# Graph attention on one core: a group's mask, scores and table are made one turn earlier

## The chip, the cores and the metric

One core of one Trainium2 chip runs the kernel. The metric is device microseconds (us) of one launch, the median of three runs.

## The reference

12,500 nodes of 128 numbers, 200,000 edges. Two layers follow each other; the change lies in the second, an attention over the edges that end in a node:

```python
a = concatenate([h[src], h[dst], emb_rel[edge_type]], axis=1) @ attn_fc_w.T
e = leaky_relu(a @ attn_fc2_w.T)
m = segment_max(e, dst)
ex = exp(e - m[dst])
alpha = ex / segment_sum(ex, dst)
node_repr = segment_sum(alpha * h[src], dst) + h @ loop_weight
```

A score e is a sum of three numbers (one of the source node, one of the target node, one of the relation) through a leaky ReLU.

## The kernel before

The kernel has stages: constants, loading, a sort of the edges by target, the first layer (messages, sums), a stage of products between the layers, `stage_attention` (lines 1552 to 1923) and `stage_out`. Only `stage_attention` is touched.

The edges stand sorted by target in 1,664 items of 128 edges; the targets of an item all lie in one tile of 128 nodes. 16 items are a group (`S`), so there are 104 groups (`GS`), and each engine has a function `one(g, r, i)` that issues its work in the turn of group g. `over` calls it for steps of four groups (`RING`, r is the place in the ring): step 0 is written out, then a hardware loop runs steps 1 to 25. A group goes through these stations:

- SP loads the targets of a group, spread over all partitions (`wide`, L1634).
- ACT copies the row numbers of a group (`put`, `g_place`, L1842). POOL gathers 16 times 128 source rows with their score into a ring of four groups (`gather`, `g_rows`, L1646). It waits for `places`, and for `summed`, the sums that free the slot.
- DVE makes the mask of the targets (`masks`, `g_mine`, L1689) and then the scores of the edges split into three bf16 parts (`scores`, L1699 to L1703), which needs the gathered rows.
- PE turns the parts (`turn`, `g_ps_t`, L1785). ACT makes the opposite of the mask (`miss`, `g_other`, L1850), copies the turned parts (`keep`, `g_table`, L1856) and the parts of the nodes' own scores (L1860).
- PE spreads the table over the mask in four quarters (`values`, L1793 and L1795, 4 x 4 items); DVE takes each quarter's maximum (`top_of`, `g_top`, L1707).
- DVE scans these to running maxima and makes the shrink factors' exponents (`runs`, L1714 to L1725). PE brings the maxima to the edges (`expand`, L1805). ACT takes the exponential (`shrinks`, L1866).
- DVE makes exponents of the edges' weights (`weighs`, L1730 to L1735), ACT the weights (`exps`, L1872 and L1874).
- In the next turn ACT makes for each of the 16 items a matrix of weights (`matrices`: `g_away` L1880, then `g_member` L1885), PE multiplies it with the rows (`sums`, L1815, four PSUM banks), and DVE adds the product to the accumulator of its tile (`adds`, L1747), whose number it loads first (`homes`).

So a turn holds the first half of group g and the second half of group g - 1, interleaved by hand. DVE's order in a turn, before the change, is: masks(g), scores(g), homes, adds 0 to 2 of g - 1, then each quarter's maximum with one add (3 to 6), runs(g), adds 7 to 11, weighs(g), adds 12 to 15. ACT's is: put(g + 2), matrices 0 to 4 of g - 1, miss(g), keep(g), matrices 5 to 15, shrinks(g), exps(g). PE's is: turn(g), sum 4 of g - 1, quarter 0, sums 5 and 6, quarter 1, sum 7, quarter 2, sum 8, quarter 3, sums 9 and 10, expand(g), sums 11 to 15, sums 0 to 3 of g.

Each small DVE operation that feeds the next is waited for by a count in the semaphore `link` (`chain`). Items are numbered j = 0 to 15 within a group, and "member 4" is the matrix of item 4.

Of the kernel before, what the change touches and what calls it, by code (L numbers as in the profile page):

```python
# [20 lines left out]
ALU = mybir.AluOpType  # L21
# [4 lines left out]
NODES, D = 12500, 128  # L26
# [26 lines left out]
SLOPE = 0.01  # L53
# [6 lines left out]
S = 16  # L60
# [14 lines left out]
def repeat(eng, count, step):  # L75

    step(0)
    with eng.Fori(1, count) as i:
        step(i)
# [1474 lines left out]
def stage_attention(nc, k):  # L1554


    with ExitStack() as ctx:
        c = Core(nc, ctx, clears=True)
        RING, SLOTS, BANKS = 4, 8, 4
        GS = ITEMS // S  # L1560
# [49 lines left out]
        turns = c.sem("g_turns")  # L1610
        block = ctx.enter_context(nc.Block())
        dsts = k.item_dst_d.rearrange("(g t) e -> g (t e)", t=S)
        READY, PER = 18, 15

        def items(g):
            return bass.ds(g * S, S)

        def over(eng, one):
            def step(i):
                for r in range(RING):  # L1620
                    one(RING * i + r, r, i)
            repeat(eng, STEPS, step)

        def before(g, r, i):

            return g - 1, (r - 1) % RING, i if r else i - 1
# [24 lines left out]
        def _(dve):  # L1651
# [38 lines left out]

            def chain(g, at, op):
                op.then_inc(link, 1)
                dve.wait_ge(link, READY + PER * g + at)

            def scores(g, r, i):
                s = r % 2
                dve.wait_ge(row_in[r], 16 * S * (i + 1))
                a = edge[:, s, :, 0]
                chain(g, 1, dve.tensor_tensor(a, rows[:, r, :, D + 1], k.z_type[:, items(g)], ALU.add))  # L1699
                chain(g, 2, dve.tensor_copy(parts[:, s, :, 0], a))  # L1700
                chain(g, 3, dve.tensor_tensor(left[:], a, parts[:, s, :, 0], ALU.subtract))
                chain(g, 4, dve.tensor_copy(parts[:, s, :, 1], left[:]))
                dve.tensor_tensor(parts[:, s, :, 2], left[:], parts[:, s, :, 1], ALU.subtract).then_inc(parted, 1)  # L1703

            def top_of(g, q):
# [4 lines left out]
            def runs(g, r, i):  # L1710
                s = r % 2
                dve.wait_ge(topped, QUAD * (g + 1))
                first = isinstance(g, int) and g == 0
                chain(g, 5, dve.tensor_tensor_scan(run[:, s], gap[:, items(g)], top[:],  # L1714
                                                   LOW if first else run[:, 1 - s, S - 1:S], ALU.add, ALU.max))
                chain(g, 6, dve.tensor_copy(run_parts[:, s, :, 0], run[:, s]))
                chain(g, 7, dve.tensor_tensor(run_left[:], run[:, s], run_parts[:, s, :, 0], ALU.subtract))
                chain(g, 8, dve.tensor_copy(run_parts[:, s, :, 1], run_left[:]))
                dve.tensor_tensor(run_parts[:, s, :, 2], run_left[:], run_parts[:, s, :, 1], ALU.subtract).then_inc(ran, 1)
                chain(g, 9, dve.tensor_tensor(sloped[:], run[:, s], own[:, items(g)], ALU.add))  # L1720
                chain(g, 10, dve.tensor_copy(peak[:, s, 0:1], peak[:, 1 - s, S:S + 1]))
                chain(g, 11, dve.scalar_tensor_tensor(peak[:, s, 1:S + 1], sloped[:], SLOPE, sloped[:], ALU.mult, ALU.max))
                wait(dve, shrunk, g - 1)
                chain(g, 12, dve.tensor_tensor(drop[:, s], peak[:, s, 0:S], gap[:, items(g)], ALU.add))
                dve.tensor_tensor(drop[:, s], drop[:, s], peak[:, s, 1:S + 1], ALU.subtract).then_inc(dropped, 1)  # L1725

            def weighs(g, r, i):
# [22 lines left out]
            def one(g, r, i):  # L1750
                then = not (isinstance(g, int) and g == 0)
                old, o = g - 1, (r - 1) % RING
                masks(g, r, i)
                scores(g, r, i)
                if then:
                    tiles = homes(old)
                    adds(old, o, tiles, 0, 3)
                for q in range(QUAD):
                    top_of(g, q)
                    if then:  # L1760
                        adds(old, o, tiles, 3 + q, 4 + q)
                runs(g, r, i)
                if then:
                    adds(old, o, tiles, 7, 12)
                weighs(g, r, i)
                if then:
                    adds(old, o, tiles, 12, S)
            over(dve, one)
            adds(GS - 1, RING - 1, homes(GS - 1), 0, S)

        @block.tensor
        def _(pe):
            pe.transpose(ps_t[0:TILES, 0:P], k.node_scores[:, 1, :], k.ident[:]).then_inc(turned0, 1)
            pe.wait_ge(copied0, 1)
            pe.wait_ge(hot, 1)
            for a in range(0, ITEMS, 512):
                m = min(512, ITEMS - a)
                pe.matmul(ps[:, a // 512, 0:m], scores_t[:], tile_hot[:, a:a + m], start=True, stop=True).then_inc(spread0, 1)
            pe.wait_ge(ones, 1)
            pe.wait_ge(owned, 1)  # L1780

            def turn(g, r, i):
                pe.wait_ge(parted, g + 1)
                wait(pe, tabled, g)
                pe.matmul(ps_t[0:3 * S, 0:P], parts[:, r % 2].rearrange("p t n -> p (t n)"), k.identb[:],  # L1785
                          start=True, stop=True).then_inc(turned, 1)

            def values(g, r, i, q):
                s = r % 2
                pe.wait_ge(tabled, g + 1)  # L1790
                pe.wait_ge(others, g + 1)
                wait(pe, topped, QUAD * g + q - 1)
                pe.matmul(ps_v[:, q % 2], k.identb[:], other[:, s, q * 512:(q + 1) * 512], start=True, stop=False)  # L1793
                for t in range(QUAD):
                    mm = pe.matmul(ps_v[:, q % 2, t * P:(t + 1) * P], pick[:, QUAD * q + t], table[:, s],  # L1795
                                   start=False, stop=(t == QUAD - 1))
                mm.then_inc(spread, 1)

            def expand(g, r, i):
                s = r % 2  # L1800
                pe.wait_ge(ran, g + 1)
                pe.wait_ge(owned, g + 2)
                wait(pe, weighed, g)
                for j in range(S):
                    mm = pe.matmul(ps_e[:, 6 * j:6 * (j + 1)], mine[:, s, j * P:(j + 1) * P], run_parts[:, s, j],  # L1805
                                   start=True, stop=True)
                mm.then_inc(expanded, 1)

            def sums(g, r, i, a, b):
                pe.wait_ge(row_in[r], 16 * S * (i + 1))  # L1810
                for j in range(a, b):
                    it = g * S + j
                    pe.wait_ge(members, it + 1)
                    wait(pe, added, it - BANKS + 1 if not isinstance(g, int) or it >= BANKS else 0)
                    pe.matmul(ps[:, j % BANKS, 0:D + 1], member[:, j % SLOTS], rows[:, r, j, 0:D + 1],  # L1815
                              start=True, stop=True).then_inc(summed, 1)

            def one(g, r, i):
                then = not (isinstance(g, int) and g == 0)
                turn(g, r, i)  # L1820
                for q, (a, b) in enumerate(((4, 5), (5, 7), (7, 8), (8, 9))):
                    if then:
                        sums(*before(g, r, i), a, b)
                    values(g, r, i, q)
                if then:
                    sums(*before(g, r, i), 9, 11)
                expand(g, r, i)
                if then:
                    sums(*before(g, r, i), 11, S)
                sums(g, r, i, 0, BANKS)  # L1830
            over(pe, one)
            sums(GS - 1, RING - 1, STEPS - 1, BANKS, S)

        @block.scalar
        def _(act):
            act.wait_ge(turned0, 1)
            act.copy(scores_t[:], ps_t[0:TILES, 0:P]).then_inc(copied0, 1)

            def put(g, r):
                if not (isinstance(g, int) and g < RING):  # L1840
                    act.wait_ge(summed, S * (g - RING + 1))
                act.copy(place[:, r], k.place_col[:, items(g)]).then_inc(places, 1)  # L1842

            def miss(g, r, i):
# [40 lines left out]
                    act.activation(member[:, j % SLOTS], away[:, j % 2], ACT.Relu, scale=minus[:, s, j:j + 1],  # L1885
                                   bias=weight[:, s, j:j + 1]).then_inc(members, 1)

            put(0, 0)
            put(1, 1)

            def one(g, r, i):
                then = not (isinstance(g, int) and g == 0)
                put(g + 2, (r + 2) % RING)
                if then:
                    matrices(*before(g, r, i), 0, 5)
                miss(g, r, i)
                keep(g, r, i)
                if then:
                    matrices(*before(g, r, i), 5, S)
                shrinks(g, r, i)  # L1900
                exps(g, r, i)
            over(act, one)
            matrices(GS - 1, RING - 1, STEPS - 1, 0, S)
# [152 lines left out]
```

## Time and profile before

| | us |
|---|---|
| median of 3 runs (lowest, highest) | 5182.68 (5175.19, 5184.73) |
| the profiled execution | 5207.29 |
| its span, first to last instruction | 5205.7 |
| first gather of the attention stage | at 2914.09 |
| last gather of the attention stage | at 5091.52 |
| last exponential of weights (L1872) | at 5131.41 |
| first operation of the stage after it | at 5148.63 |

The page of the profile has the engines' busy times, the span in 40 slices, the DMA queues, the chain that ended last and the costliest groups of instructions. The chain of this kernel breaks off in the last stage, so the attention stage is read from the timeline: in it each line has its start and duration in us, the engine, the line of the code, the tiles written and read, and in brackets how long the engine sat idle before it and what ended that. "issue" is idle time with no releaser in the profile. The attention loop takes the last 43% of the span.

### The profile page before, as it was taken

How to read it: one execution, taken by the hardware profiler on the slowest of the kernel's cores; microseconds unless marked ns; L12 is line 12 of the kernel's file. 1: busy time of each engine (PE TensorE's matmuls, PEld its weight loads, DVE VectorE, ACT ScalarE, POOL GpSimd, SP SyncE). 2: the span in 40 equal slices, each digit the busy share in tenths (PEclk: the TensorE clock that was granted, in tenths of full speed). 3: DMA queues.
4: the chain of work that ended last, by engine and by line, in shares of the span. 5: the costliest groups of instructions: out<-in, count | busy, mean ns of one | idle time of the engine just before them, and what ended most of it. 6: DMA issues, size and time to landing. Idle time of an engine off the chain costs nothing. (4 is left out here: it accounts for less than half of the span.)

```text
span 5205.7 us, 114388 instructions
## 1 busy us (share of the span) xinstructions
PE 3672.9 (71%) x23652; PEld 2753.4 (53%) x23757; DVE 3334.5 (64%) x10133; ACT 2664.3 (51%) x6780; POOL 3522.0 (68%) x3736
## 2 busy tenths in 40 slices
PE   1386667788778878886765477777777777777774
PEld 1265555666666666665664344444444444444442
DVE  6276557888787878887346555555555555555555
ACT  0141113444444434443762277777777777777774
POOL 2177777777777777777860477777777777777770
PEclk8598888999999999999996655555555555555555
DMA  4786437876787656665654533333333333333334
GB/s 117 143 195 150 101 95 178 209 190 168 186 207 199 173 161 171 168 167 149 183 162 112 113 78 77 78 81 75 76 75 76 75 76 79 75 75 76 75 77 108
DMA packets 581960, 654.34 MB, mean 126 GB/s; under 512 B 95392, under 2 KB 513047, under 8 KB 581621
## 3 DMA queue, kind: packets, MB, share of 16 engines
q1 hardware_dynamic: 395183, 391.56, 30.8%
q0 software_dynamic: 109344, 227.28, 17.2%
q10 hardware_dynamic: 77094, 32.50, 2.6%
q14 instruction: 311, 2.55, 0.2%
q8 instruction: 28, 0.46, 0.0%
HBM read 459.58 MB, written 191.43 MB: 125 GB/s over the span
## 5 line engine op out<-in xcount | busy, mean ns | idle before, releaser
L1210 POOL DMA_INDIRECT message_rows<-m_rows,m_place x1664 | 1686.7, 1014 | 565.6 <-issue 467.8
L1646 POOL DMA_INDIRECT g_rows<-h_rows,g_place x1664 | 1595.2, 959 | 584.7 <-issue 407.2
L1815 PE MATMUL g_ps<-g_rows,g_member 128*128 128x129 f32 x3328 | 1200.7, 495 | 427.6 <-ACT g_member L1885 231.0
L1815 PEld LDWEIGHTS g_ps<-g_rows,g_member 128*128 128x128 f32 x3328 | 833.1, 311 | 719.3 <-issue 333.1
L1119 ACT COPY m_rows<-m_ps_rows 128x512 f32<-128x512 f32 x416 | 243.5, 585 | 1367.8 <-DMA message_rows<-m_rows,m_place 962.9
L1885 ACT ACTIVATE g_member<-g_away,g_weight,g_minus 128x128 f32<-128x128 f32 x1664 | 820.0, 493 | 60.4
L1747 DVE SCALAR_TENSOR_TENSOR acc<-acc,g_shrink,g_ps 128x129 f32 x1664 | 577.9, 347 | 362.6 <-DVE acc L1747 196.2
L1056 PE MATMUL m_ps_sum<-m_back,m_match 128*128 128x128 f32 x4992 | 664.0, 283 | 110.9 <-DVE sum_rows L939 51.8
L1056 PEld LDWEIGHTS m_ps_sum<-m_back,m_match 128*128 128x128 f32 x4992 | 595.7, 193 | 138.3 <-DVE sum_rows L939 75.3
L1880 ACT ACTIVATE g_away<-iota,dst_cols 128x128 f32<-128x128 f32 x1664 | 644.4, 387 | 0.0
L1040 PE MATMUL m_ps_rows<-node_rows,m_member 128*128 x3328 | 517.5, 303 | 148.9 <-issue 136.0
L939 DVE TENSOR_TENSOR sum_rows<-sum_rows,m_ps_sum 128x128 f32 x1248 | 357.7, 287 | 337.6 <-PE m_ps_sum L1056 120.6
L1707 DVE TENSOR_REDUCE g_top<-g_ps_v 128x4 f32<-128x512 f32 x416 | 287.8, 692 | 440.8 <-PE g_ps_v L1795 407.6
L1040 PEld LDWEIGHTS m_ps_rows<-node_rows,m_member 128*128 128x128 f32 x3328 | 438.6, 206 | 201.0 <-issue 200.5
L1127 ACT ACTIVATE m_match<-iota,m_back 128x128 f32<-128x128 f32 x1248 | 409.6, 393 | 71.0 <-PE m_ps_sum L1056 68.1
L1025 PE MATMUL m_ps_both<-base,ident 128*128 128x392 f32 x832 | 412.3, 580 | 0.0
L1020 PE MATMUL m_ps_count<-m_hot,allb 128*128 128x98 bf16 x1664 | 149.1, 214 | 300.2 <-DVE m_hot L899 265.2
L1795 PE MATMUL g_ps_v<-g_table,g_pick 48*128 48x128 bf16 x1664 | 252.0, 305 | 100.4 <-ACT g_table L1856 77.7
L909 DVE TENSOR_TENSOR m_chosen<-m_hot,m_ps_both 128x456 f32<-128x456 bf16 x416 | 260.6, 627 | 40.3 <-PE m_ps_both L1030 38.9
L1020 PEld LDWEIGHTS m_ps_count<-m_hot,allb 128*128 128x128 bf16 x1664 | 93.6, 101 | 357.3 <-issue 244.8
L1795 PEld LDWEIGHTS g_ps_v<-g_table,g_pick 48*128 48x128 bf16 x1664 | 141.9, 127 | 240.8 <-issue 240.8
L895 DVE TENSOR_SCALAR m_member<-m_wide,iota_p 128x512 f32<-128x512 bf16 x416 | 207.4, 499 | 89.7 <-DMA m_high<-item_high 67.8
(283 smaller groups left out, 4753.3 us busy)
## 6 DMA issues: line engine op xcount, KB each, us to landing
m_back<-message_rows SPq DMA_DIRECT2D x416, 387.0 KB
m_wide<-item_dst SPq DMA_DIRECT2D x416, 128.0 KB
g_wide<-item_dst SPq DMA_DIRECT2D x104, 512.0 KB
message_rows<-zero SPq DMA_DIRECT2D x350, 129.0 KB, 8.2
m_high<-item_high SPq DMA_DIRECT2D x416, 87.0 KB
message_rows<-m_rows,m_place POOLq DMA_INDIRECT x1664
g_rows<-h_rows,g_place POOLq DMA_INDIRECT x1664
p_pre<-pre_rows SPq DMA_DIRECT2D x14, 448.0 KB, 3.9
```

The costliest lines, as they stand in the source:

```text
L939: dve.tensor_tensor(mine, mine, total[:, s, q], ALU.add).then_inc(added, 1)
L1025: pe.matmul(rank, k.ident[:], bc(k.base[:, s].unsqueeze(1), [P, W, TILES]), start=True, stop=False)
L1040: mm = pe.matmul(ps_rows[:, s, t, :], member[:, s, t, :], k.u[:, bass.ds(tiles[t], 1), :].squeeze(1), start=True, stop=True)
L1056: mm = pe.matmul(total[:, r % 2, q], match[:, r % 2, 2 * q + j], chunks[:, r, 2 * q + j, 0:D], start=(j == 0), stop=(j == 1))
L1127: op = act.activation(match[:, r % 2, n], k.iota[:], ACT.Abs, scale=-1.0, bias=chunks[:, r, n, D:D + 1])
L1210: pool.indirect_dma_start(k.table_d[:], bass.IndirectOffsetOnAxis(place[:, r, t:t + 1], 0), rows[:, r, t, :], None).then_inc(landed[r], 16)
L1646: pool.indirect_dma_start(rows[:, r, j, 1:D + 2], None, k.h1_d[:], bass.IndirectOffsetOnAxis(place[:, r, j:j + 1], 0)).then_inc(row_in[r], 16)
L1747: dve.scalar_tensor_tensor(acc, acc, shrink[:, r % 2, j:j + 1], ps[:, j % BANKS, 0:D + 1], ALU.mult, ALU.add).then_inc(added, 1)
L1795: mm = pe.matmul(ps_v[:, q % 2, t * P:(t + 1) * P], pick[:, QUAD * q + t], table[:, s], start=False, stop=(t == QUAD - 1))
L1815: pe.matmul(ps[:, j % BANKS, 0:D + 1], member[:, j % SLOTS], rows[:, r, j, 0:D + 1], start=True, stop=True).then_inc(summed, 1)
L1880: act.activation(away[:, j % 2], k.iota[:], ACT.Abs, scale=-1.0, bias=k.dst_col[:, bass.ds(it, 1)]).then_inc(distances, 1)
L1885: act.activation(member[:, j % SLOTS], away[:, j % 2], ACT.Relu, scale=minus[:, s, j:j + 1], bias=weight[:, s, j:j + 1]).then_inc(members, 1)
```

## The change

Every engine does the first part of a group in the turn before its own. On DVE, masks and scores of group g + 1 stand behind runs(g) and ahead of adds 7 to 11. On PE, turn(g + 1) stands between expand(g) and sums 11 to 15 of g - 1. On ACT, all 16 matrices of g - 1 are made in one piece, and miss(g + 1) and keep(g + 1) stand between shrinks(g) and exps(g). The row numbers are put three groups ahead instead of two, and the copy waits for the landed rows of the ring slot's last user (`row_in`) instead of its sums. The first group's parts stand ahead of the loop; the last step of four groups is written out behind the loop, since its last group has no successor. The counts in `link` are renumbered.

```diff
--- before.py
+++ after.py
@@ -1610,7 +1610,7 @@
         turns = c.sem("g_turns")
         block = ctx.enter_context(nc.Block())
         dsts = k.item_dst_d.rearrange("(g t) e -> g (t e)", t=S)
-        READY, PER = 18, 15
+        READY, FIRST, PER = 18, 4, 15
 
         def items(g):
             return bass.ds(g * S, S)
@@ -1619,7 +1619,15 @@
             def step(i):
                 for r in range(RING):
                     one(RING * i + r, r, i)
-            repeat(eng, STEPS, step)
+            repeat(eng, STEPS - 1, step)
+            step(STEPS - 1)
+
+        def after(g, r, i):
+
+            return g + 1, (r + 1) % RING, i if r < RING - 1 else i + 1
+
+        def last(g):
+            return isinstance(g, int) and g == GS - 1
 
         def before(g, r, i):
 
@@ -1690,16 +1698,22 @@
 
             def chain(g, at, op):
                 op.then_inc(link, 1)
-                dve.wait_ge(link, READY + PER * g + at)
+                dve.wait_ge(link, READY + FIRST + PER * g + (at - FIRST if last(g) and at > 12 else at))
+
+            def chain_scores(g, at, op):
+                if isinstance(g, int) and g == 0:
+                    chain(0, at - FIRST, op)
+                else:
+                    chain(g - 1, 8 + at, op)
 
             def scores(g, r, i):
                 s = r % 2
                 dve.wait_ge(row_in[r], 16 * S * (i + 1))
                 a = edge[:, s, :, 0]
-                chain(g, 1, dve.tensor_tensor(a, rows[:, r, :, D + 1], k.z_type[:, items(g)], ALU.add))
...
                 dve.tensor_tensor(parts[:, s, :, 2], left[:], parts[:, s, :, 1], ALU.subtract).then_inc(parted, 1)
 
             def top_of(g, q):
@@ -1711,17 +1725,17 @@
                 s = r % 2
                 dve.wait_ge(topped, QUAD * (g + 1))
                 first = isinstance(g, int) and g == 0
-                chain(g, 5, dve.tensor_tensor_scan(run[:, s], gap[:, items(g)], top[:],
+                chain(g, 1, dve.tensor_tensor_scan(run[:, s], gap[:, items(g)], top[:],
                                                    LOW if first else run[:, 1 - s, S - 1:S], ALU.add, ALU.max))
...
                 dve.tensor_tensor(drop[:, s], drop[:, s], peak[:, s, 1:S + 1], ALU.subtract).then_inc(dropped, 1)
 
             def weighs(g, r, i):
@@ -1750,8 +1764,6 @@
             def one(g, r, i):
                 then = not (isinstance(g, int) and g == 0)
                 old, o = g - 1, (r - 1) % RING
-                masks(g, r, i)
-                scores(g, r, i)
                 if then:
                     tiles = homes(old)
                     adds(old, o, tiles, 0, 3)
@@ -1760,11 +1772,16 @@
                     if then:
                         adds(old, o, tiles, 3 + q, 4 + q)
                 runs(g, r, i)
+                if not last(g):
+                    masks(*after(g, r, i))
+                    scores(*after(g, r, i))
                 if then:
                     adds(old, o, tiles, 7, 12)
                 weighs(g, r, i)
                 if then:
                     adds(old, o, tiles, 12, S)
+            masks(0, 0, 0)
+            scores(0, 0, 0)
             over(dve, one)
             adds(GS - 1, RING - 1, homes(GS - 1), 0, S)
 
@@ -1817,7 +1834,6 @@
 
             def one(g, r, i):
                 then = not (isinstance(g, int) and g == 0)
-                turn(g, r, i)
                 for q, (a, b) in enumerate(((4, 5), (5, 7), (7, 8), (8, 9))):
                     if then:
                         sums(*before(g, r, i), a, b)
@@ -1825,9 +1841,12 @@
                 if then:
                     sums(*before(g, r, i), 9, 11)
                 expand(g, r, i)
+                if not last(g):
+                    turn(*after(g, r, i))
                 if then:
                     sums(*before(g, r, i), 11, S)
                 sums(g, r, i, 0, BANKS)
+            turn(0, 0, 0)
             over(pe, one)
             sums(GS - 1, RING - 1, STEPS - 1, BANKS, S)
 
@@ -1836,9 +1855,8 @@
             act.wait_ge(turned0, 1)
             act.copy(scores_t[:], ps_t[0:TILES, 0:P]).then_inc(copied0, 1)
 
-            def put(g, r):
-                if not (isinstance(g, int) and g < RING):
-                    act.wait_ge(summed, S * (g - RING + 1))
+            def put(g, r, turn):
+                wait(act, row_in[r], 16 * S * turn)
                 act.copy(place[:, r], k.place_col[:, items(g)]).then_inc(places, 1)
 
             def miss(g, r, i):
@@ -1885,19 +1903,21 @@
                     act.activation(member[:, j % SLOTS], away[:, j % 2], ACT.Relu, scale=minus[:, s, j:j + 1],
                                    bias=weight[:, s, j:j + 1]).then_inc(members, 1)
 
-            put(0, 0)
-            put(1, 1)
+            for r in range(RING - 1):
+                put(r, r, 0)
+            miss(0, 0, 0)
+            keep(0, 0, 0)
 
             def one(g, r, i):
                 then = not (isinstance(g, int) and g == 0)
-                put(g + 2, (r + 2) % RING)
+                if not isinstance(g, int) or g + RING - 1 < GS:
+                    put(g + RING - 1, (r + RING - 1) % RING, i if r == 0 else i + 1)
                 if then:
-                    matrices(*before(g, r, i), 0, 5)
-                miss(g, r, i)
-                keep(g, r, i)
-                if then:
-                    matrices(*before(g, r, i), 5, S)
+                    matrices(*before(g, r, i), 0, S)
                 shrinks(g, r, i)
+                if not last(g):
+                    miss(*after(g, r, i))
+                    keep(*after(g, r, i))
                 exps(g, r, i)
             over(act, one)
             matrices(GS - 1, RING - 1, STEPS - 1, 0, S)
```

## Rows read from the trace of the kernel before

**Rows 1.** Busy times (x count) by engine, clock, DMA; groups by line: masks

```profile
2957.00:5131.40 2174.40, 1601.55 (x7004) 1049.25 (x7107) 1241.18 (x4116) 1601.79 (x4015) 1560.50 (x1637) 0.50 0.32 75
...
L1689 DVE TENSOR_SCALAR g_mine<-g_wide,iota_p 128x2048 bf16<-128x2048 bf16 x103 | 82.7, 803 | 73.2 <-issue 73.1
```

**Rows 2.** Timeline of ACT, line L1872: start us, us, engine, line; idle before and releaser in brackets

```profile
2956.49 0.22 ACT L1872 ACTIVATE g_weight<-g_weigh 128x16 f32<-128x16 f32 x1 [0.61 <-DVE g_weigh L1735]
...
2980.97 0.22 ACT L1872 ACTIVATE g_weight<-g_weigh 128x16 f32<-128x16 f32 x1 [3.22 <-DVE g_weigh L1735]
...
4033.80 0.22 ACT L1872 ACTIVATE g_weight<-g_weigh 128x16 f32<-128x16 f32 x1 [3.32 <-DVE g_weigh L1735]
...
4057.09 0.22 ACT L1872 ACTIVATE g_weight<-g_weigh 128x16 f32<-128x16 f32 x1 [3.31 <-DVE g_weigh L1735]
...
4077.30 0.22 ACT L1872 ACTIVATE g_weight<-g_weigh 128x16 f32<-128x16 f32 x1 [3.31 <-DVE g_weigh L1735]
...
5131.41 0.21 ACT L1872 ACTIVATE g_weight<-g_weigh 128x16 f32<-128x16 f32 x1 [3.32 <-DVE g_weigh L1735]
```

**Rows 3.** Timeline of POOL: first gathers of groups 2 and 29

```profile
2963.23 0.94 POOL L1646 DMA_INDIRECT g_rows<-h_rows,g_place  x1 [0.30 <-issue]
...
3508.68 1.34 POOL L1646 DMA_INDIRECT g_rows<-h_rows,g_place  x1 [0.30 <-issue]
```

**Rows 4.** Timeline of ACT and PE in the turn that starts at 4057.09

```profile
4058.00 0.49 ACT L1885 ACTIVATE g_member<-g_away,g_weight,g_minus 128x128 f32<-128x128 f32 x1
...
4058.62 3.18 PE L1815 MATMUL g_ps<-g_rows,g_member 128*128 128x129 f32 x8 [1.47 <-ACT g_member L1885]
...
4061.27 0.49 ACT L1885 ACTIVATE g_member<-g_away,g_weight,g_minus 128x128 f32<-128x128 f32 x1
4061.67 1.99 ACT L1850 ACTIVATE g_other<-g_mine,g_low 128x2048 bf16<-128x2048 bf16 x1
...
4067.33 0.80 PE L1815 MATMUL g_ps<-g_rows,g_member 128*128 128x129 f32 x2
```

**Rows 5.** Timeline of DVE in the same turn

```profile
4058.86 0.35 DVE L1747 SCALAR_TENSOR_TENSOR acc<-acc,g_shrink,g_ps 128x129 f32 x1 [0.21 <-DVE acc L1747]
4059.13 0.88 DVE L1689 TENSOR_SCALAR g_mine<-g_wide,iota_p 128x2048 bf16<-128x2048 bf16 x1
...
4060.86 0.19 DVE L1703 TENSOR_TENSOR g_parts<-g_left,g_parts 128x16 bf16<-128x16 f32 x1
4062.37 0.35 DVE L1747 SCALAR_TENSOR_TENSOR acc<-acc,g_shrink,g_ps 128x129 f32 x1 [1.32 <-PE g_ps L1815]
...
4065.12 0.69 DVE L1707 TENSOR_REDUCE g_top<-g_ps_v 128x4 f32<-128x512 f32 x1 [1.27 <-PE g_ps_v L1795]
...
4069.13 0.69 DVE L1707 TENSOR_REDUCE g_top<-g_ps_v 128x4 f32<-128x512 f32 x1 [0.74 <-PE g_ps_v L1795]
...
4071.69 0.24 DVE L1714 TENSOR_TENSOR_SCAN g_run<-g_gap,g_run,g_top 128x16 f32<-128x16 f32 x1
...
4073.56 0.17 DVE L1725 TENSOR_TENSOR g_drop<-g_drop,g_peak 128x16 f32<-128x16 f32 x1
4073.85 0.35 DVE L1747 SCALAR_TENSOR_TENSOR acc<-acc,g_shrink,g_ps 128x129 f32 x1
```

**Rows 6.** Timeline of ACT and DVE in the turn that starts at 4033.80

```profile
4037.17 0.20 ACT L1842 COPY g_place<-place_cols 128x16 int32 x1 [2.91 <-issue]
...
4041.39 1.99 ACT L1850 ACTIVATE g_other<-g_mine,g_low 128x2048 bf16<-128x2048 bf16 x1
...
4044.83 0.69 DVE L1707 TENSOR_REDUCE g_top<-g_ps_v 128x4 f32<-128x512 f32 x1 [1.25 <-PE g_ps_v L1795]
```

**Rows 7.** Timeline of DVE and POOL in the first two turns

```profile
2955.43 0.20 DVE L1725 TENSOR_TENSOR g_drop<-g_drop,g_peak 128x16 f32<-128x16 f32 x1
...
2961.98 0.94 POOL L1646 DMA_INDIRECT g_rows<-h_rows,g_place  x1 [0.30 <-issue]
...
2964.61 0.19 DVE L1699 TENSOR_TENSOR g_edge<-g_rows,z_type 128x16 f32<-128x16 f32 x1 [7.49 <-DMA g_rows<-h_rows,g_place]
```

More of the change, by code:

```diff
@@ L1698, in scores @@
                 a = edge[:, s, :, 0]
-                chain(g, 1, dve.tensor_tensor(a, rows[:, r, :, D + 1], k.z_type[:, items(g)], ALU.add))
-                chain(g, 2, dve.tensor_copy(parts[:, s, :, 0], a))
-                chain(g, 3, dve.tensor_tensor(left[:], a, parts[:, s, :, 0], ALU.subtract))
-                chain(g, 4, dve.tensor_copy(parts[:, s, :, 1], left[:]))
+                chain_scores(g, 1, dve.tensor_tensor(a, rows[:, r, :, D + 1], k.z_type[:, items(g)], ALU.add))
+                chain_scores(g, 2, dve.tensor_copy(parts[:, s, :, 0], a))
+                chain_scores(g, 3, dve.tensor_tensor(left[:], a, parts[:, s, :, 0], ALU.subtract))
+                chain_scores(g, 4, dve.tensor_copy(parts[:, s, :, 1], left[:]))
                 dve.tensor_tensor(parts[:, s, :, 2], left[:], parts[:, s, :, 1], ALU.subtract).then_inc(parted, 1)
@@ L1713, in runs @@
                 first = isinstance(g, int) and g == 0
-                chain(g, 5, dve.tensor_tensor_scan(run[:, s], gap[:, items(g)], top[:],
+                chain(g, 1, dve.tensor_tensor_scan(run[:, s], gap[:, items(g)], top[:],
                                                    LOW if first else run[:, 1 - s, S - 1:S], ALU.add, ALU.max))
-                chain(g, 6, dve.tensor_copy(run_parts[:, s, :, 0], run[:, s]))
-                chain(g, 7, dve.tensor_tensor(run_left[:], run[:, s], run_parts[:, s, :, 0], ALU.subtract))
-                chain(g, 8, dve.tensor_copy(run_parts[:, s, :, 1], run_left[:]))
+                chain(g, 2, dve.tensor_copy(run_parts[:, s, :, 0], run[:, s]))
+                chain(g, 3, dve.tensor_tensor(run_left[:], run[:, s], run_parts[:, s, :, 0], ALU.subtract))
+                chain(g, 4, dve.tensor_copy(run_parts[:, s, :, 1], run_left[:]))
                 dve.tensor_tensor(run_parts[:, s, :, 2], run_left[:], run_parts[:, s, :, 1], ALU.subtract).then_inc(ran, 1)
-                chain(g, 9, dve.tensor_tensor(sloped[:], run[:, s], own[:, items(g)], ALU.add))
-                chain(g, 10, dve.tensor_copy(peak[:, s, 0:1], peak[:, 1 - s, S:S + 1]))
-                chain(g, 11, dve.scalar_tensor_tensor(peak[:, s, 1:S + 1], sloped[:], SLOPE, sloped[:], ALU.mult, ALU.max))
+                chain(g, 5, dve.tensor_tensor(sloped[:], run[:, s], own[:, items(g)], ALU.add))
+                chain(g, 6, dve.tensor_copy(peak[:, s, 0:1], peak[:, 1 - s, S:S + 1]))
+                chain(g, 7, dve.scalar_tensor_tensor(peak[:, s, 1:S + 1], sloped[:], SLOPE, sloped[:], ALU.mult, ALU.max))
                 wait(dve, shrunk, g - 1)
-                chain(g, 12, dve.tensor_tensor(drop[:, s], peak[:, s, 0:S], gap[:, items(g)], ALU.add))
+                chain(g, 8, dve.tensor_tensor(drop[:, s], peak[:, s, 0:S], gap[:, items(g)], ALU.add))
                 dve.tensor_tensor(drop[:, s], drop[:, s], peak[:, s, 1:S + 1], ALU.subtract).then_inc(dropped, 1)
```

## The prediction

> **What bounds the kernel now.** I read the busy times of the attention loop first. Over 2174 us ACT is busy 1602 us (74%), PE 1602 us, POOL 1561 us, DVE 1241 us (57%), and the granted TensorE clock is 0.50, its lower level of 1.2 GHz [rows 1]. No engine is full, so the question is which waits close the circle from one group to the next. I then looked for an instruction that comes once in a group: the exponential of the weights on ACT (L1872), called E here. From 2980.97 to 5131.41 lie 102 groups, so a group takes 21.08 us; a plain one is 4057.09 to 4077.30, 20.21 us, and ACT sat idle 3.31 us before each E, waiting for DVE's `weighs` [rows 2]. POOL can go faster: from group 2 to group 29 its gathers ran at (3508.68 - 2963.23) / 27 = 20.20 us a group [rows 3], while the consumers needed 21.08; over the whole loop, to its last gather at 5091.52, it made 20.88, so it waited for them later on. So POOL follows, and the circle on ACT, PE and DVE is the bound.
>
> That circle, in the plain turn, counted from E = 4057.09: ACT makes members 0 to 4; member 4 ends at 4061.76 (E + 4.67) [rows 4]. Then the opposite mask takes ACT 1.99 us [rows 4], the table is copied, PE spreads the first quarter, and DVE's first maximum starts at 4065.12 (E + 8.03). The maxima and sums take turns until `runs` starts at 4071.69 (6.57 later) and ends at 4073.73; adds 7 to 11 start at 4073.85, `weighs` follows, and the next E is at 4077.30, 3.45 after add 7 [rows 2, 5]. From `runs` to E DVE has no other wait than for its own results.
>
> **The change, part by part.** All sums are made against the profiled execution, 5207.3 us (span 5205.7); the median of the runs is 24.6 us lower, and I carry the difference in us over to it.
>
> 1. *miss and keep leave the piece between members 4 and 5.* In the plain turn the first maximum starts 3.45 us after miss starts, in the turn of rows 6 it is 4044.83 - 4041.39 = 3.44 us [rows 4 to 6], so one figure serves for all. After the change the first quarter waits only for sum 4. A sum started 0.13 us after its member ended (4058.49 to 4058.62), and from the start of a lone sum to the maximum of the quarter behind it go 4069.13 - 4067.33 = 1.80 us [rows 4, 5]. So the first maximum starts at 4061.76 + 0.13 + 1.80 = 4063.69 instead of 4065.12: 1.43 us gained. Sum 4 also needs add 0; that came at 4062.37, 1.32 us after the scores' end, and now follows add 15 (end 4059.21) directly, so at about 4060.5 [rows 5]: in time. Bounds: 1.1 us if PE's quarter is later than I count, 1.6 if the following sums, whose members now wait ready, close up a little.
>
> 2. *masks and scores on DVE.* They filled DVE while ACT was making members 0 to 4 and the opposite mask, so they cost nothing: this is their cover, and it goes. Now they stand between `runs` and adds 7 to 11, on the one stretch where DVE is the circle. From add 15's end (4059.21) to the scores' end (4061.05) go 1.84 us, with a mask of 0.88 us [rows 5]; the mask's mean is 0.80 us [rows 1], which gives 1.76. I take 1.78, with 1.7 and 1.9 as bounds. Queued behind them are adds 7 to 11 and `weighs`, and for these wait ACT (E) and PE (sums 11 to 15, whose banks the adds free).
>
> 3. *miss and keep at their new place.* ACT's 16 members now end at E + 4.67 + 11 x 0.82 (the spacing of members 0 to 4, (4061.27 - 4058.00) / 4) = E + 13.7. `runs` starts 1.43 earlier, at E + 13.2, and ends at E + 15.2; the mask ends at E + 16.0, miss at about E + 18.1, keep by E + 18.8, and the next E comes at E + 20.5. So ACT's 3.31 us idle do hide this part: nothing is paid for it, with 1.7 us of room.
>
> 4. *turn on PE, the row numbers, POOL, SP.* The turn now has to wait for the scores, about 1.9 us behind `expand`, and sums 11 to 15 queue behind it; but sum 11 waits for add 7 anyway, which is just as late. Nothing. The row numbers are put earlier, which frees POOL of a wait; it isn't the bound, so nothing. Gathers of a group must now be there some 7 us earlier, and POOL is up to three groups ahead: nothing in the steady state. SP's load of the next targets is released by masks and gets earlier: nothing.
>
> So the circle becomes 20.21 - 1.43 + 1.78 = 20.56 us, 0.35 us longer a group. Over 102 groups: +35.7 us.
>
> 5. *The start.* Scores(1) now stand ahead of weighs(0). They must wait for the gathers of group 1: the last was issued at 2961.98, and DVE went on at 2964.61, 2.63 us later [rows 7]. The first E was at 2956.49; it now comes 1.1 (scores) and 0.9 us (`weighs`, by 2956.49 less the end of `runs` at 2955.63 [rows 2, 7]) after 2964.61, at 2966.6. Runs(1) then starts at 2980, and scores(2) wait for group 2's last gather, 15 x 1.25 after 2963.23, so landed at 2984.6; with 1.1, 0.1 and 3.45 us behind it the second E comes at 2989.3 instead of 2980.97: +8.3 us. Group 3 lands in time.
>
> 6. *The end.* Group 103 has no successor: -1.8 us. The last step is written out, and so one turn-round of the loop falls away, which cost 2.91 us between E and the next place copy [rows 6]: -2.9 us.
>
> The sum: 35.7 + 8.3 - 1.8 - 2.9 = +39.3 us. 5207.3 + 39.3 = 5246.6 for a profiled execution, and 5182.7 + 39.3 = **5222.0 us** for the median. With the bounds of parts 1 and 2, the difference per group lies between 0.1 and 0.8 us, which alone gives +14 to +85; I hold 0.15 to 0.6 for likely, +19 to +65.
>
> **The rule that speaks for the change.** By busy share ACT (and PE with it) leads at 74% and DVE comes last at 57% [rows 1], and the change relieves ACT's circle and loads DVE's. The Trainium skill, *Perfetto Trace Analysis*, section "Identifying the Most-Contended Engine", says to take the engine with the highest occupancy for the bottleneck and to work on it first. By it this change moves 2.5 us to where ACT idles, and the time falls as in rival A. My sum goes the other way, since the idle time ahead of E lies on ACT while DVE has none there; no row yet shows which wins.
>
> **The rivals.**
>
> A, *faster: POOL's pace.* If masks and scores fit into gaps that DVE has anyway, or if the maxima start earlier than I think, the circle falls below 20.20 us and POOL sets the pace [rows 3]. The sign turns where part 1 brings more than part 2 costs; POOL's pace is reached when the difference is 0.88 us a group (21.08 less 20.20), as with a cost of 0.55 in part 2. Then the last gather starts at 2963.23 + 102 x 20.20 - 1.25 = 5022.4 and lands at 5025.0; scores, adds and `weighs` give the E of group 102 at 5029.7, a last turn without masks and scores (20.21 - 1.43 = 18.8) that of group 103 at 5048.5, where now it is 5131.41 [rows 2]. That is -83 us: 5100 us. Partial forms lie between. For it speaks that ACT has 3.3 us to gain; against it, that DVE's stretch from `runs` to E has no gap that these operations could use. 18%.
>
> B, *no change: the two cancel.* Part 1 brings all that part 2 costs (1.78). Left are 8.3 - 1.8 - 2.9 = +3.6 us: 5186 us. Against it stands that member 4 can't end earlier than it does. 13%.
>
> C, *the edit is slower by more.* PE is held at `turn`, and adds 12 to 15 wait for sums 12 to 15. If that put 0.5 us more on each group, +51 us come on top: 5273. Against it, four sums took 3.18 us [rows 4], less than the 3.45 from add 7 to E in which they have to be made: 5%.
>
> That the change doesn't do what it says can be left out: the orders stand in the code.
>
> **How the numbers follow.** Forecast 64%, C 5%, B 13%, A with its partial forms 18%. A measurement of this kernel can tell about 0.2% (10 us) from no change. Slower by more: 64 + 5 = 69%. The same: 13%. Faster: 18%. The forecast's own range is 5202 to 5248. To hold 8 in 10 the range takes in B and stops short of A: 5180 to 5248.
>
> **What would show it.** Right: E's distance in a plain turn is about 20.5 us and the mean about 21.4; ACT's idle time before E falls from 3.3 to under 2 us; the first maximum starts at E + 6.6; from `runs` to E it is 7.4 us instead of 5.6; POOL still waits for `summed`. Wrong: gathers 20.2 us a group to the end and DVE waiting for rows before L1699 (rival A); a maximum that still starts at E + 8 (part 1 fails), or an E 5.6 us after `runs` (part 2 fails).

## The result and the profile after

The changed kernel takes 5191.7 us (median of 19 runs, 5184.6 to 5199.7) against 5182.2 us; the ratio is 1.0020 with a 95% interval of 1.0014 to 1.0026, so it is 9.5 us slower. In another set of runs it came out at 1.0015 (1.0006 to 1.0024). The forecast was +39.3 us: the sign held, the size was four times too large, and the time lies where rival B put it.

The profiled execution has a span of 5189.3 us against 5205.7, although the kernel is slower: its first gather of the attention stage starts at 2888.66 instead of 2914.09, and these 25 us come from the stages ahead, which are the same code. So the stage alone is compared, by its own distances. The busy times over a stretch as long as that of [rows 1]:

```profile
core 0: us, PE busy (x) PEld busy (x) DVE busy (x) ACT busy (x) POOL busy (x), PEclk, DMA share, GB/s
2931.50:5105.90 2174.40, 1580.22 (x6961) 1028.35 (x7064) 1234.30 (x4094) 1608.06 (x4000) 1565.40 (x1638) 0.50 0.30 75
```

The busy times of PE, DVE, ACT and POOL are within 1.4% of what they were, and the granted TensorE clock is 0.50 as before, its lower level of 1.2 GHz. The exponentials of the weights (E, now L1890; those of before are [rows 2]):

```profile
2941.56 0.21 ACT L1890 ACTIVATE g_weight<-g_weigh 128x16 f32<-128x16 f32 x1
...
2964.56 0.22 ACT L1890 ACTIVATE g_weight<-g_weigh 128x16 f32<-128x16 f32 x1 [2.66 <-DVE g_weigh L1749]
...
4064.64 0.21 ACT L1890 ACTIVATE g_weight<-g_weigh 128x16 f32<-128x16 f32 x1 [2.10 <-DVE g_weigh L1749]
...
4085.03 0.22 ACT L1890 ACTIVATE g_weight<-g_weigh 128x16 f32<-128x16 f32 x1 [2.10 <-DVE g_weigh L1749]
...
5035.49 0.22 ACT L1890 ACTIVATE g_weight<-g_weigh 128x16 f32<-128x16 f32 x1 [2.11 <-DVE g_weigh L1749]
...
5115.73 0.22 ACT L1890 ACTIVATE g_weight<-g_weigh 128x16 f32<-128x16 f32 x1 [3.24 <-DVE g_weigh L1749]
```

The same E of group 99 in the kernel before:

```profile
5047.19 0.22 ACT L1872 ACTIVATE g_weight<-g_weigh 128x16 f32<-128x16 f32 x1 [3.32 <-DVE g_weigh L1735]
```

From the first gather to the second E it was 66.88 us and is 75.90: +9.02. From there over 98 turns to group 99, 2066.22 and 2070.93: +4.71, or 0.05 us a turn. The last four turns took 84.22 and take 80.24: -3.98. Together +9.75 us, where the medians differ by 9.5. A second trace of the changed kernel (e10) has the same stretches at 76.35, 2071.09 and 80.19 us. So a start that costs 9 us, an end that brings 4, and a circle that is as long as before.

A plain turn of the changed kernel, ACT first and then DVE:

```profile
4068.83 0.49 ACT L1903 ACTIVATE g_member<-g_away,g_weight,g_minus 128x128 f32<-128x128 f32 x1
...
4080.63 2.00 ACT L1868 ACTIVATE g_other<-g_mine,g_low 128x2048 bf16<-128x2048 bf16 x1 [0.56 <-DVE g_mine L1697]
```

```profile
4067.91 0.35 DVE L1761 SCALAR_TENSOR_TENSOR acc<-acc,g_shrink,g_ps 128x129 f32 x1 [1.15 <-PE g_ps L1832]
...
4071.17 0.69 DVE L1721 TENSOR_REDUCE g_top<-g_ps_v 128x4 f32<-128x512 f32 x1 [1.79 <-PE g_ps_v L1812]
...
4073.29 0.69 DVE L1721 TENSOR_REDUCE g_top<-g_ps_v 128x4 f32<-128x512 f32 x1 [1.17 <-PE g_ps_v L1812]
...
4077.55 0.24 DVE L1728 TENSOR_TENSOR_SCAN g_run<-g_gap,g_run,g_top 128x16 f32<-128x16 f32 x1
...
4079.65 0.17 DVE L1739 TENSOR_TENSOR g_drop<-g_drop,g_peak 128x16 f32<-128x16 f32 x1
4079.76 0.75 DVE L1697 TENSOR_SCALAR g_mine<-g_wide,iota_p 128x2048 bf16<-128x2048 bf16 x1
...
4081.29 0.18 DVE L1717 TENSOR_TENSOR g_parts<-g_left,g_parts 128x16 bf16<-128x16 f32 x1
4081.58 0.35 DVE L1761 SCALAR_TENSOR_TENSOR acc<-acc,g_shrink,g_ps 128x129 f32 x1
```

This turn is the second of its four, the one of [rows 4, 5] the first; the table below compares like with like. Against [rows 4, 5]: the first maximum starts at E + 6.53 (forecast 6.6, before 8.03), `runs` at E + 12.91 (before 14.60), add 7 4.03 us after `runs` (before 2.16), and the next E 7.48 us after `runs` (before 5.61). DVE still stands idle 1.79 and 1.17 us ahead of the first two maxima: that is where masks and scores could have gone.

### The profile page after: what moved, and what is told of

It is laid out like the page before. It is cut to its first block and busy times, and to the rows that moved or that the text cites. A ratio compares the mean times of both kernels' runs of the same rounds, so it can differ in the third digit from the quotient of the medians.

```text
span 5189.3 us, 114010 instructions
## 1 busy us (share of the span) xinstructions
PE 3656.4 (70%) x23652; PEld 2732.8 (53%) x23757; DVE 3337.5 (64%) x10133; ACT 2676.4 (52%) x6778; POOL 3530.4 (68%) x3736
## 5 line engine op out<-in xcount | busy, mean ns | idle before, releaser
L1832 PE MATMUL g_ps<-g_rows,g_member 128*128 128x129 f32 x3328 | 1180.4, 491 | 298.9 <-ACT g_member L1903 171.6
L1130 ACT ACTIVATE m_match<-m_match,ones 128x384 f32<-128x384 f32 x416 | 255.9, 615 | 13.5
```

## The experiments

Times are medians beside runs of the kernel before on the same chip; ratios are to that kernel.

**e1: masks and scores into DVE's wait for PE.**

```diff
 adds(old, o, tiles, 0, 3)
+if not last(g): masks(*after(g, r, i)); scores(*after(g, r, i))
 for q in range(QUAD): top_of(g, q) ...
 runs(g, r, i)
-if not last(g): masks(*after(g, r, i)); scores(*after(g, r, i))
```

> The changed kernel with masks and scores of group g + 1 put where DVE waits for PE, ahead of the first quarter's maximum, in place of behind runs. Theory (the circle from E to E runs over DVE from runs to E, and these six operations cost it 1.8 us a group, while they cost nothing ahead of the maximum): the plain circle falls from 20.45 to about 18.7 us, below POOL's 20.05, so POOL sets the pace; the last gather comes some 73 us earlier, the last E 94 us earlier: about 5098 us. Rival (the cost of that stretch is hidden, or POOL or PE is the bound already): within 10 us of the changed kernel's 5192.

Measured 5114.7 us against 5189.7: 0.9854 (0.9838 to 0.9870), 1.5% faster than before and 1.7% faster than the changed kernel. The mean distance of two E is 20.25 us. The waits in the stretch from 3500 to 4500 us (engine, line, whom it waited for: us in total, times, longest) name the new bound:

```profile
DVE g_top L1721 <- PE g_ps_v L1812: 98.9, 128, 1.2
...
DVE g_edge L1713 <- DMA g_rows<-h_rows,g_place: 73.2, 32, 4.4
ACT g_weight L1890 <- DVE g_weigh L1749: 53.8, 48, 1.2
```

The wait for gathered rows doesn't exist in this stretch of the kernel before or of the changed one. The theory held in direction and mechanism. Against the changed kernel it is 75 + 9.5 = 85 us, where 94 were expected: POOL made 20.24 us a group from group 2 to its last and not 20.05.

**e2: ACT's order undone, the rest as changed.**

```diff
-matrices(*before(g, r, i), 0, S); shrinks(g, r, i); miss/keep(*after(g, r, i)); exps(g, r, i)
+matrices(*before(g, r, i), 0, 5); miss(g, r, i); keep(g, r, i)
+matrices(*before(g, r, i), 5, S); shrinks(g, r, i); exps(g, r, i)
```

> The changed kernel on DVE and PE, with ACT's order as it was before (members 0 to 4, miss and keep of g, members 5 to 15). Theory (two terms, 1.8 us of gain from E to runs by the order on ACT, 1.8 us of cost from runs to E on DVE): only the cost is left, 22.1 us in a plain turn, +175 us against the changed kernel: about 5365 us. Rival (the order on ACT brings little, since PE's sums are what the maxima wait for): under +50 us.

Measured 5375.5 us, 1.0358 (1.0341 to 1.0376): less the changed kernel's 0.20% that is 3.4% or 175 us, as expected: the cost stands alone. A plain turn of it:

```profile
4008.62 0.22 ACT L1890 ACTIVATE g_weight<-g_weigh 128x16 f32<-128x16 f32 x1 [5.04 <-DVE g_weigh L1749]
...
4013.19 1.99 ACT L1868 ACTIVATE g_other<-g_mine,g_low 128x2048 bf16<-128x2048 bf16 x1
...
4030.91 0.22 ACT L1890 ACTIVATE g_weight<-g_weigh 128x16 f32<-128x16 f32 x1 [5.14 <-DVE g_weigh L1749]
```

```profile
4016.64 0.69 DVE L1721 TENSOR_REDUCE g_top<-g_ps_v 128x4 f32<-128x512 f32 x1 [3.30 <-PE g_ps_v L1812]
4018.96 0.69 DVE L1721 TENSOR_REDUCE g_top<-g_ps_v 128x4 f32<-128x512 f32 x1 [1.38 <-PE g_ps_v L1812]
...
4023.21 0.25 DVE L1728 TENSOR_TENSOR_SCAN g_run<-g_gap,g_run,g_top 128x16 f32<-128x16 f32 x1
```

22.29 us between two E, ACT idle 5 us before each, and the second maximum 2.32 us after the first, where the changed kernel has 2.12.

The means over 23 or 24 turns of each place in the ring (E of groups 5 to 98), by the timelines; the fourth turn holds the turn-round of the loop:

| us | before | changed | e2 |
|---|---|---|---|
| E to first maximum | 8.02, 8.02, 8.29, 10.92 | 6.61, 6.53, 6.53, 9.31 | 8.09, 8.02, 8.02, 10.73 |
| first to second maximum | 2.32, 2.33, 2.32, 2.38 | 2.12 in all | 2.32, 2.32, 2.32, 2.39 |
| E to `runs` | 14.59, 14.60, 14.87, 17.55 | 13.02, 12.90, 12.90, 15.68 | 14.70, 14.60, 14.60, 17.38 |
| `runs` to next E | 5.63, 5.77, 5.83, 5.63 | 7.40, 7.58, 7.61, 7.59 | 7.64, 7.66, 7.70, 7.39 |

So ahead of `runs` 1.78 us are gained in the mean and from its start on 1.83 are paid: 1.76 between its end and add 7, where masks and scores stand, and 0.07 within `runs` itself.

**e6: half a mask more on DVE.**

```diff
+dve.tensor_scalar(spare[:], wide[:, s, 0:1024], k.iota_p[:, 0:1], None, ALU.is_equal)
 dve.tensor_scalar(mine[:, s], wide[:, s], k.iota_p[:, 0:1], None, ALU.is_equal).then_inc(minds, 1)
```

> The changed kernel with one more operation on DVE ahead of each mask, a mask of 1024 of the 2048 columns into a spare tile, some 0.36 to 0.40 us. Theory (DVE's stretch from runs to E is on the circle to the full): +37 to +41 us, about 5230 us. Rival (POOL sets the pace of the changed kernel, at 20.0 to 20.2 us a group): POOL's slack hides it, under +10 us.

Measured 1.0101 (1.0085 to 1.0116); against the changed kernel's 1.0020 that is 0.81%, 42 us, or 0.41 us a group. The operation starts 0.40 us ahead of the mask:

```profile
4063.05 0.49 DVE L1698 TENSOR_SCALAR g_spare<-g_wide,iota_p 128x1024 bf16<-128x1024 bf16 x1
4063.45 0.75 DVE L1699 TENSOR_SCALAR g_mine<-g_wide,iota_p 128x2048 bf16<-128x2048 bf16 x1
```

That is just above the 37 to 41 us of the theory: all of it lies on the circle. POOL had slack; in the changed kernel it waits for sums to free its slots (waits from 3500 to 4500 us):

```profile
POOL g_rows L1654 <- PE g_ps L1832: 106.5, 213, 2.4
...
ACT g_weight L1890 <- DVE g_weigh L1749: 99.8, 47, 2.2
```

**e4: the last step written out, alone.** In the kernel before, `repeat(eng, STEPS, step)` becomes `repeat(eng, STEPS - 1, step)` and `step(STEPS - 1)`.

> The kernel before with its last step written out behind the loop and nothing else. Theory: one turn-round of the loop fewer, -2.7 us, about 5179.5 us, and in the trace 20.4 us instead of 23.1 for the turn ahead of group 100. Rival: the longer code costs as much as it saves: 5182 us.

Measured 0.9993 (0.9984 to 1.0003), which tells no difference. In the trace the turn ahead of group 100 does shorten, from 22.96 to 20.76 us, but the last four turns together take 83.20 us instead of 84.22: the two turns behind it take 20.76 and 21.01 us written out, and 20.26 and 20.33 in the loop. The last takes 20.67 in both.

**e7: the row numbers three groups ahead, on top of e4.**

```diff
-act.wait_ge(summed, S * (g - RING + 1))
+wait(act, row_in[r], 16 * S * turn)
-put(g + 2, (r + 2) % RING)
+put(g + RING - 1, (r + RING - 1) % RING, i if r == 0 else i + 1)
```

> The kernel of e4 (before, last step written out) with the row numbers put three groups ahead, as the change has it, and nothing else. Theory (the place copy came late in two turns of four: 0.28 us after E in the third, 0.17 us in the fourth, and 0.07 us are lost in the first): -0.38 us in four groups, -9.5 us against e4, 5176 us. Rival (the differences come from elsewhere in the change): 5185 us.

Measured 5179.7 us, 0.9987 (0.9978 to 0.9996), against e4's 0.9993 some 0.06% or 3 us less where 9.5 were expected; the intervals don't separate the two. From the first gather to the last E its trace has 2210.5 us and that of e4 2216.7: -6.2. In the third turn of the kernel before the place copy came late:

```profile
4013.12 0.21 ACT L1872 ACTIVATE g_weight<-g_weigh 128x16 f32<-128x16 f32 x1 [3.32 <-DVE g_weigh L1735]
...
4013.76 0.20 ACT L1842 COPY g_place<-place_cols 128x16 int32 x1 [0.17 <-issue]
```

In e7 no plain turn has that, and E to `runs` is 14.59 instead of 14.87 there. In the mean of the four turns E to `runs` is 0.1 us shorter. A part of it comes back in the first turn (20.39 us instead of 20.22).

**e5 and e9: the start.** e5 puts weighs(0) ahead of masks(1) and scores(1) on DVE.

> The changed kernel with one exception at the start: weighs(0) stands ahead of masks(1) and scores(1), so that it doesn't wait for the gathers of group 1. Theory (the change gains 1.8 and pays 1.8 us a group, and its whole loss of 9.5 us is the start): 8 to 10 us less than the changed kernel, 5182 to 5184 us, no difference from the kernel before. Rival (the loss is a bit in every group, and the start is caught up later): 5190 to 5192 us.

Measured 1.0027 (1.0018 to 1.0036): no gain, and the first E still came 52.95 us after the first gather. The wait for group 1's rows stands in ACT's queue too, as keep(1) ahead of exps(0).

> As e5, but with the first group's order as it was before on all three engines: on DVE weighs(0) ahead of masks(1) and scores(1), on ACT exps(0) and members 0 to 4 of group 0 ahead of miss(1) and keep(1), on PE sums 0 to 3 of group 0 ahead of turn(1). Theory (in e5 the wait for the rows of group 1 still stood in ACT's queue, as keep(1) ahead of exps(0), so E0 did not move; the start is worth 8 to 10 us): the first E comes 42.4 us after the first gather and the second 67 to 68 us after it, as before, and the time is 8 us below the changed kernel's. Rival (the start is caught up within some groups, and the loss is spread): no difference from the changed kernel.

> The changed kernel itself, on the same chip and beside the same runs of the kernel before as e9, so that the two can be compared: 9 us above the kernel before.

Measured 1.0019 (1.0009 to 1.0028) for e9 and 1.0015 (1.0006 to 1.0024) for e10. The first E moved as expected, to 42.5 us, but the second came at 75.7 us and not at 67 (2894.41 is e9's first gather):

```profile
2936.90 0.21 ACT L1899 ACTIVATE g_weight<-g_weigh 128x16 f32<-128x16 f32 x1 [0.63 <-DVE g_weigh L1754]
...
2970.13 0.21 ACT L1899 ACTIVATE g_weight<-g_weigh 128x16 f32<-128x16 f32 x1 [2.67 <-DVE g_weigh L1754]
```

```profile
2965.54 0.18 DVE L1718 TENSOR_TENSOR g_edge<-g_rows,z_type 128x16 f32<-128x16 f32 x1 [6.16 <-DMA g_rows<-h_rows,g_place]
```

DVE waited 6.16 us for group 2's rows. In the changed kernel the same instruction waits 2.19 us:

```profile
2959.99 0.18 DVE L1713 TENSOR_TENSOR g_edge<-g_rows,z_type 128x16 f32<-128x16 f32 x1 [2.19 <-DMA g_rows<-h_rows,g_place]
```

So my expectation for both was wrong: moving one group's wait doesn't help, since the second E is tied to the third group's rows. The loss is the filling of a longer pipeline: each E now needs one more group landed, and the consumers, 21.1 us a turn, never make up the 9 us. The traces say this; no run took the loss away. What should take it away, the old order for as long as POOL is less than a group ahead, was not tried.

**e8: masks ahead of the first maximum, scores behind the second and its add.**

```diff
+if not last(g): masks(*after(g, r, i))
 for q in range(QUAD):
     top_of(g, q) ...
+    if q == 1 and not last(g): scores(*after(g, r, i))
```

> As e1, but with the scores behind the second quarter's maximum and its add, and the masks alone ahead of the first maximum. Theory (POOL sets the pace, so only the way from the last landed row to the end counts, which is some 3 us shorter; the circle grows by 0.4 us to about 19.2 us in a plain turn and stays under POOL's 20.2): 3 to 8 us below e1, about 5109 us. Rival (the circle with its turn-round of the loop is too near POOL's pace): 5115 to 5125 us.

Measured 5107.4 us, 0.9853 (0.9838 to 0.9868). By the ratios it can't be told from e1; its trace has 2140.8 us from the first gather to the last E, e1's 2148.7, but e1's was the slowest of its four runs, so the 3 to 8 us expected are not shown. DVE waits for rows more often and never long (3500 to 4500 us):

```profile
DVE g_top L1721 <- PE g_ps_v L1813: 109.9, 102, 1.2
...
DVE g_edge L1713 <- DMA g_rows<-h_rows,g_place: 68.5, 50, 2.6
```

Both versions are faster than either kernel of this case.

## Why the forecast had the sign and missed the size

The circle was to bring +35.7 us over 102 turns and brought +4.7 over the 98 compared; start and end were to bring +3.6 and brought +5.0. So the sign held mostly by the start. The circle's own 4.7 us are under the 10 us that the forecast said a measurement can tell, and their sign is not shown.

1. *What bounds.* Right. e6 shows that DVE's stretch from `runs` to E is on the circle to the full, and POOL still waits for sums in the changed kernel.
2. *Part 2, the cost of masks and scores.* Right: 1.78 forecast, 1.83 measured in the mean (1.76 without what `runs` itself grew), 1.87 in the turn shown.
3. *Part 1, the gain ahead of `runs`.* This is the step that failed: 1.43 forecast (bounds 1.1 to 1.6), 1.78 measured. I carried over 6.57 us from the first maximum to `runs`, with the following sums closing up "a little" left to the bound. The table splits what was missed. 0.2 us in every turn lie between the first and the second maximum: sums 5 and 6 stand there, and before the change their members were made only after miss and keep. Now they lie ready, and e2, which puts miss and keep back, has the 2.32 us back. A further 0.28 us of the third turn and a part of the fourth's gain, 0.1 us in the mean, came from the earlier row numbers, which I costed at nothing because they free POOL; that they also take a wait off ACT ahead of member 0 escaped me. Under 0.1 us is left: from the end of member 4 to the first maximum the turn shown has 1.85 us (4069.32 to 4071.17) where I counted 1.93. Sums 5 and 6 before, with member 6, and in the changed kernel:

```profile
4065.01 1.43 PE L1815 MATMUL g_ps<-g_rows,g_member 128*128 128x129 f32 x4
4065.09 0.49 ACT L1885 ACTIVATE g_member<-g_away,g_weight,g_minus 128x128 f32<-128x128 f32 x1
...
4071.07 1.23 PE L1832 MATMUL g_ps<-g_rows,g_member 128*128 128x129 f32 x4
```

4. *The sum.* It is a difference of two terms of the same size, so an error of 0.3 us in one, times 102, was nearly all of the forecast. The range for the likeliest case rested on bounds that the trace could have narrowed: member 6 ended at 4065.58 in the plain turn (the row at 4065.09), and sum 6 could not start before.
5. *Part 3, ACT.* Right: miss started at E + 16.0, and 2.10 us of idle time were left (forecast 1.7), since keep ended at E + 18.3 and not 18.8.
6. *Part 5, the start.* Right in size: +8.3 forecast, +9.02 measured, and by the mechanism named, as the row at 2959.99 shows.
7. *Part 6, the end.* -4.7 forecast, -3.98 measured. The missing successor brought 1.94 us (20.67 to 18.73; forecast 1.8). The turn-round brought 2.15 (22.96 to 20.81; forecast 2.9), since the turn ahead of group 100 is still longer than the 20.35 us of the two behind it, which are about as long as before (20.26 and 20.33).
8. *The rivals.* B is what happened, by its own words (part 1 brings what part 2 costs), though I gave it 13%. What its 5186 us lack is mainly the circle's 4.7. What I held against it, that member 4 can't end earlier, was true and beside the point. A did not happen, but e1 and e8 show its end state: DVE waiting for rows, 20.2 us a group, and 1.5% less time.

The Trainium skill (*Perfetto Trace Analysis*, "Identifying the Most-Contended Engine") has the engine with the highest occupancy as the one to work on first; the traces of this case do not bear that out. What the maxima waited for on ACT, the busiest, was shortened, its busy share stayed at 74%, and the time did not fall. e1, in which only DVE, the least busy, was reordered, brought 85 us against the changed kernel.

## What to carry to other kernels

An operation moved off one engine's part of a circle is paid where it lands: look at the landing place for a wait long enough to hold it, here the 1.8 and 1.2 us before the maxima, and not just for free engines. When a forecast is the difference of two near terms, follow both chains instruction by instruction to the end, as each unconsidered 0.2 us counts once in every turn. Making work one turn earlier also ties the start to one more transfer, and a start lost that way comes back only if the consumers are faster than the supplier.

## What the hardware showed that I had not expected

The turn-round of the loop leaves ACT and DVE idle for 2.9 us each in the kernel before ([rows 6] for ACT). On PE none shows: its sum 0 started 0.13 us after member 0 ended (4038.20), but PE waited 4.48 us there for that member, and a turn-round of its own would lie hidden in this wait.

```profile
4037.71 0.49 ACT L1885 ACTIVATE g_member<-g_away,g_weight,g_minus 128x128 f32<-128x128 f32 x1
4038.33 3.18 PE L1815 MATMUL g_ps<-g_rows,g_member 128*128 128x129 f32 x8 [4.48 <-ACT g_member L1885]
...
4038.81 0.92 DVE L1689 TENSOR_SCALAR g_mine<-g_wide,iota_p 128x2048 bf16<-128x2048 bf16 x1 [2.91 <-issue]
```

And a gather on POOL, mostly 0.94 us, took up to 4.06 us while DVE prepared the nodes' own scores ahead of the loop (2912.09 to 2920.25). That the two belong together is read from their times alone:

```profile
2914.07 3.21 POOL L1654 DMA_INDIRECT g_rows<-h_rows,g_place  x1 [0.30 <-issue]
2917.59 4.06 POOL L1654 DMA_INDIRECT g_rows<-h_rows,g_place  x1 [0.31 <-issue]
2921.95 0.94 POOL L1654 DMA_INDIRECT g_rows<-h_rows,g_place  x1 [0.30 <-issue]
```

In e4 the written-out turns of groups 100 and 101 were slower than the same turns in the loop, 20.76 and 21.01 us against 20.26 and 20.33. In the changed kernel they were not: 20.35 both, where the same places in its loop have 20.42 and 20.48. Why is open.
